# The fourth sequence's key norms made inside the quantised network, with GpSimd taking row work there, and a new order in the opening of the first cross attention

## The chip, the cores and the metric

The kernel runs on 1 core of one Trainium2 chip. The metric is device time in microseconds (us) of one execution. The engines are named as the profile names them: PE is TensorE, DVE is VectorE, ACT is ScalarE, POOL is GpSimd, SP is SyncE, which issues most DMAs.

## The reference, cut to what matters

A decoder of two layers works on 8 sequences of 256 tokens and width 256; a context of 8 x 1601 rows of width 128 feeds both cross attentions. Three of its six parts are touched:

```python
# first cross attention (16 heads of 16): main keys and 16 last keys ("dca"), both normed per head
k_dca = _ln(kv_dca[:, :, 0], kn_dca_w, kn_dca_b)
q = _ln((x @ Wq + bq).reshape(b, s1, H, HD), qn_w, qn_b)
k = _ln(kv[..., :HD], kn_w, kn_b)
ctx = _attn(qT, k, v) + _attn(qT, k_dca, v_dca)
return ctx @ Wo + bo
...
# quantised network: two linears, activations rounded to 8 bits, weights to -1, 0, 1
xn = rmsnorm(x, g); scale = 127.0 / max(abs(xn)); xq = clip(round(xn * scale), -128, 127) / scale
gate, v = split(bitlinear(x, w_gate, g_gate)); z = bitlinear(gate * sigmoid(gate) * v, w_down, g_down)
...
# second cross attention (16 heads of 128)
q = rmsnorm(q, gq); k = rmsnorm(k, gk)
attn = softmax(einsum('bqhd,bkhd->bhqk', q, k) * scale); out = einsum('bhqk,bkhd->bqhd', attn, v)
```

## The kernel before, in words

The parts run one after the other, each as a block of five instruction lists, one for each engine, written out by hand; an engine works its list in order, and waits are waits on semaphores. Nothing reorders it. x stays in SBUF as 16 tiles of 128 rows (`k.x`).

**First cross attention (`cross_attention_0`, tiles xa_).** It works through 8 sequences and, in each, 4 groups of 4 heads, with 13 key tiles each. A software pipeline prepares the keys of group n+3, the key columns of group n+2 and the row maxima of group n+1 beside the scores of group n. Before its loop stands an opening that fills this pipeline, in this order on DVE: wait for all 41 weight and bias loads (L754, `weights`); clear `va` (L757); centre the weights (L766 to L768); write the ones that mask the last keys through `qst`, PE and `kf` into the key columns (L774 to L786); fold the value bias into `bo` through PE (L787 to L790); then the rows of sequence 0 (`rows`, `row_norm`), its queries (`take_queries`, `sum_queries`), the keys of group 0 (`take_keys`, `sum_keys`), the splitting of queries into three bf16 parts (`split_queries`, `query_columns`), the splitting of the normed keys (`split_first`, `split_second`), the same for group 1, the keys of group 2, and the 8 maxima of group 0 (`maximum`, L877, L879). POOL norms queries and keys (`norm_queries`, `weigh`, `norm_keys`: a power of -1/2 at L705, then three products and sums). SP issues `w13` and `b13`, the norm's weight and bias, once for each of 12 key tiles (24 loads), and six more halves. PE transposes the key parts to columns in groups of eight transposes (`key_columns`, L1159), which ACT copies out; for group 1 all seven such groups stand ahead of the 8 `fill` products (L1169) that feed the maxima.

**Quantised network (`bit_mlp`, tiles bit_).** Once per run the weights are rounded on DVE (L1899 to L1912) and the moments of all rows taken. Then come 16 tiles of 128 rows. For tile n DVE forms h from the up product's PSUM (L1961), weighs it to hg (L1965), takes the scale of its mean square from ACT's sum (L1967) and the largest hg (L1968), adds the output of tile n-1 to x (L1952), makes the quantised rows of tile n+2 (`rows`: L1943, L1945, L1932 to L1938) and quantises hg to hq (L1932 to L1938). PE transposes the quantised rows, multiplies up and down. ACT makes the squares of h with their sum (`hsq`, L1997), silu (L1988) and the copies from PSUM. POOL does one power of one column per tile (L1889).

**Second cross attention (`cross_attention_1`, tiles xb_).** It works through 8 sequences of 16 heads. In step b, beside the heads of sequence b, 52 key units (`key_unit`, L2534: 128 keys by 4 heads each, squared by ACT at L2410 and summed by DVE at L2300) give the norms `rk` of the keys of sequence b+1, unless that sequence is early: with `EARLY = 2` steps 0 and 1 make none, since the norms of sequences 0 to 2 are made in the experts' part. The norms of sequence 3 are made in step 2. DVE's `rsqrt` (L84 to L92: eleven small instructions) makes a root without POOL.

## Time and profile before

| | us |
|---|---|
| median of 3 runs | 4671.29 (4665.45 to 4672.73) |
| the profiled execution | 4663.75 |
| its span | 4662.0 |
| PE, DVE, ACT, POOL busy | 4070.9, 2951.8, 2625.2, 1082.1 |

The span is one core's time from its first instruction to its last; about 1.75 us of the execution's time lie outside it. Times below are counted from the span's start. A row of the timeline gives the start, the busy time, the engine, the line, the operation, output and inputs, and in brackets the idle time of the engine just before it with what ended it. A row of the windows gives the stretch, its length, the busy time of PE, PE's weight loads, DVE, ACT and POOL with their instructions in brackets, the granted clock of PE (1.00 is 2.4 GHz, 0.5 is 1.2 GHz), and DMA's share and GB/s. Busy shares are means over parts with different limits, so each part is read for itself.

### The profile page before, as it was taken

The page shows a single profiled execution, that of the slowest core. Times are in us where ns is not written, and L with a number is a line of the kernel's source. Part 1 is how long each engine was busy: PE and PEld are TensorE (multiplying, and loading weights), DVE is VectorE, ACT ScalarE, POOL GpSimd, SP SyncE. Part 2 cuts the span into 40 slices and gives each one's busy share as a digit, 9 for nine tenths or more (in the row PEclk, how much of TensorE's full clock was granted, in tenths as well). Part 3 has the DMA queues.
Part 4 walks back from the last instruction along what each step waited for, and adds up shares of the span by engine and source line. Part 5 has one row for each costly group of instructions (what it writes and reads, how often), then busy time and mean ns, then how long its engine had stood idle before and what let it go on. Part 6 is the DMA issues. An engine that isn't in the chain of part 4 may idle for free. (4 is left out here: it accounts for less than half of the span.)

```text
span 4662.0 us, 77368 instructions
## 1 busy us (share of the span) xinstructions
PE 4070.9 (87%) x26947; PEld 2890.5 (62%) x26947; DVE 2951.8 (63%) x5391; ACT 2625.2 (56%) x5477; POOL 1082.1 (23%) x692
## 2 busy tenths in 40 slices
PE   7738999999985699546999999999999999999798
PEld 4424555555543496213787787787777777788644
DVE  4346777777754424776666666666676666666575
ACT  4416777777874424423666666666666666666200
POOL 0035565655613402501000012111121111200000
PEclk9858999999997899766999999999999999999799
DMA  0000000000004288200000000000000000000000
GB/s 24 19 11 8 9 9 9 9 9 2 9 1 153 97 271 269 70 0 15 1 8 8 1 15 1 15 1 8 9 1 15 1 15 1 1 1 1 8 0 18
DMA packets 92256, 130.97 MB, mean 28 GB/s; under 512 B 15016, under 2 KB 80848, under 8 KB 90576
## 3 DMA queue, kind: packets, MB, share of 16 engines
q1 hardware_dynamic: 82704, 101.31, 6.8%
q0 software_dynamic: 9216, 25.18, 1.6%
q8 instruction: 211, 3.46, 0.3%
q14 instruction: 125, 1.02, 0.1%
HBM read 93.42 MB, written 33.03 MB: 27 GB/s over the span
## 5 line engine op out<-in xcount | busy, mean ns | idle before, releaser
L2550 PE MATMUL xb_pS<-xb_qe,xbw_eT 128*128 128x256 f32 x3328 | 845.4, 384 | 35.0 <-ACT xb_qe L2404 29.5
L2618 PEld LDWEIGHTS xb_pV<-xb_eK,xb_sc 128*128 128x128 f32 x6656 | 777.2, 192 | 56.9 <-issue 31.1
L2618 PE MATMUL xb_pV<-xb_eK,xb_sc 128*128 128x129 f32 x6656 | 783.2, 276 | 8.2 <-ACT xb_sc L2475 4.5
L2425 ACT ACTIVATE xb_sc<-xb_pS,xbw_rk 128x256 f32<-128x256 f32 x1536 | 637.9, 471 | 217.9 <-PE xb_pS L2550 200.5
L2550 PEld LDWEIGHTS xb_pS<-xb_qe,xbw_eT 128*128 128x128 f32 x3328 | 589.6, 192 | 143.1 <-issue 39.5
L2371 DVE TENSOR_TENSOR xb_sc<-xb_sc,xb_pM 128x1664 f32<-128x1664 f32 x256 | 471.7, 1884 | 126.4 <-PE xb_pM L2639 125.4
L1065 ACT ACTIVATE xa_probs<-xa_pS 128x512 f32<-128x512 f32 x832 | 453.4, 598 | 72.1 <-PE xa_pS L1196 54.6
L2475 ACT ACTIVATE xb_sc<-xb_sc 128x1664 f32<-128x1664 f32 x256 | 407.4, 1591 | 30.2 <-DVE xb_sc L2371 30.2
L877 DVE TENSOR_REDUCE xa_mpart<-xa_pA 128x1 f32<-128x1024 f32 x256 | 313.2, 1223 | 113.8 <-PE xa_pA L1169 111.5
L2313 DVE TENSOR_TENSOR xb_most<-xb_most,xb_sc 128x768 f32<-128x768 f32 x256 | 244.6, 956 | 209.3 <-ACT xb_sc L2425 206.9
L1207 PE MATMUL xa_pY<-xa_probs,xa_va 128*32 128x256 f32 x3584 | 280.5, 391 | 0.4 <-ACT xa_probs L1065 0.4
L705 POOL TENSOR_TENSOR xa_kr<-xa_kv,keep_minus_half 128x52 f32<-128x52 f32 x32 | 277.3, 8665 | 2.5
L1196 PE MATMUL xa_pS<-xa_qTs,xa_kT 98*128 98x256 bf16 x1664 | 262.9, 274 | 15.4 <-ACT xa_probs L1065 14.9
L2427 ACT ACTIVATE xb_sc<-xb_pS,xb_dead,xbw_rk 128x256 f32<-128x256 f32 x128 | 72.2, 564 | 360.8 <-PE xb_pS L2550 360.8
L2300 DVE TENSOR_REDUCE xb_kss<-xb_sq 128x4 f32<-128x512 f32 x260 | 177.8, 684 | 144.5 <-ACT xb_sq L2410 137.8
L2534 PE MATMUL xb_pS<-xbw_wk,xbw_eT 128*128 128x512 f32 x520 | 265.7, 593 | 0.0
L994 ACT ACTIVATE xa_kT<-xa_pT 96x1024 bf16<-96x1024 bf16 (+1 forms) x224 | 215.4, 962 | 34.5 <-PE xa_pT L1159 29.0
L2245 POOL TENSOR_TENSOR xb_kss<-xb_kss,xb_eps 128x16 f32<-128x16 f32 x65 | 14.2, 218 | 946.1 <-DVE xb_kss L2300 946.1
L1196 PEld LDWEIGHTS xa_pS<-xa_qTs,xa_kT 98*128 98x128 bf16 x1664 | 142.0, 97 | 132.2 <-ACT xa_probs L1065 59.3
L2410 ACT ACTIVATE xb_sq<-xb_pS 128x512 f32<-128x512 f32 x324 | 193.0, 596 | 54.6 <-PE xb_pS L2534 47.5
L2246 POOL TENSOR_TENSOR xbw_rk<-xb_kss,keep_minus_half 128x16 f32<-128x16 f32 x65 | 188.8, 2905 | 5.1
L2253 POOL TENSOR_TENSOR xb_qss<-xb_qss,xb_eps 128x8 f32<-128x8 f32 x32 | 6.6, 205 | 754.7 <-DVE xb_qss L2295 754.7
(482 smaller groups left out, 7047.0 us busy)
## 6 DMA issues: line engine op xcount, KB each, us to landing
exp_wa<-in_moe_w13T SPq DMA_DIRECT2D x64, 352.0 KB, 4.5
expert_in<-route_zeros SPq DMA_DIRECT2D x4, 2048.0 KB, 20.0
exp_xs<-expert_in SPq DMA_DIRECT2D x64, 128.0 KB, 3.5
expert_out<-exp_yo SPq DMA_DIRECT2D x64, 128.0 KB, 3.7
xbw_eT<-in_ctxT SPq DMA_DIRECT2D x8, 800.5 KB, 4.4
xa_eT<-in_ctxT SPq DMA_DIRECT2D x8, 792.5 KB, 4.1
xb_eK<-in_ctx_rows SPq DMA_DIRECT2D x8, 768.0 KB
exp_wb<-in_moe_w2T SPq DMA_DIRECT2D x64, 88.0 KB
```

The costliest lines, as they stand in the source:

```text
L705: chain.link(nc.gpsimd.tensor_tensor(kr[:, :], kv[:, :], k.minus_half[:, 0:KT * G], ALU.pow))
L877: nc.vector.tensor_reduce(mpart[:, t, i, 0:1], pA[:, :, :].rearrange("p a n -> p (a n)"), AX.X, ALU.max).then_inc(a_free, 1)
L1065: nc.scalar.activation(probs[:, (g * KT + kt) % 2 * 2 + half, :], pS[:, half, :], ACT.Exp, scale=SCALE).then_inc(probs_ready, 1)
L1196: last = pe.matmul(pS[:, half, a * S:(a + 1) * S], kT[:, g, 2 * half + a, kt * P:kt * P + P], qTs[:, g % 2, 2 * half + a, :], start=True, ...
L1207: last = pe.matmul(pY[PAD * i:PAD * i + PAD, lo:lo + S], va[:, g, slot, i, :], pr, start=slot in (0, KT), stop=slot >= KT - 1, tile_positi ...
L2313: chain.link(nc.vector.tensor_tensor(most[:, :, :], most[:, :, :], sc[:, par, 3 + 3 * part:6 + 3 * part, :], ALU.max))
L2371: nc.vector.tensor_tensor(z, z, pM[:, 1, t * P:(t + 1) * P].unsqueeze(1).to_broadcast([P, KT, P]), ALU.subtract).then_inc(sub_ready, 1)
L2425: ins = nc.scalar.activation(dst, src, ACT.Copy, scale=r)
L2475: nc.scalar.activation(z, z, ACT.Exp).then_inc(probs_ready, 1)
L2534: pe.matmul(pS[:, at_, :], eT[:, par, t * P:t * P + P], wk[:, g * C:(g + 1) * C], start=True, stop=True).then_inc(filled, 1)
L2550: last = pe.matmul(pS[:, at_, (kt % 2) * S:(kt % 2) * S + S], eT[:, epar, kt * P:kt * P + P], qe[:, par, :], start=True, stop=True)
L2618: last = pe.matmul(pV[:, t, 0:HD + 1], sc[:, sp_, kt, t * P:(t + 1) * P], eK[:, par, kt, 0:HD + 1], start=kt == 0, stop=kt == KT - 1)
```

## The change

1. Opening of the first cross attention. `w13` and `b13` are loaded once and copied over the key tiles by DVE (four copies each), so 41 loads become 19. DVE no longer waits for the loads at its start: the ones in `qst`, the rows of sequence 0, the clearing of `va` and the key columns of ones come first, then the wait, then the centring. The norm of group 0's keys moves from POOL to DVE (`rsqrt` with the new tile `room`, then three products and sums), and group 0's keys are split before the queries are. The value bias goes through PE behind the projection of group 1's keys. On PE the seven groups of group 1's key columns stand between the first seven `fill` products.
2. Quantised network. PE projects, ACT squares and sums, the 52 key units of sequence 3: 20 (`AHEAD`) before the first tile, then two in each of the 16 tiles, through one PSUM bank (`pN`). POOL makes xg (two instructions), the rounding of xq (three) and hg (one) in place of DVE; DVE keeps the largest values, the scales and the rounding of hg. The tile loops of PE and ACT are written out. The context of sequence 3 is loaded with the other weights (`eX`).
3. Second cross attention. `EARLY` is 3, so step 2 makes no key units; the root over sequence 3's 128 x 208 sums is made by DVE's `rsqrt` in head 2 of step 0.

```diff
@@ first cross attention @@
-                for t in range(KT - 1):
-                    rows(w13[:, t, :], knwd)
-                    rows(b13[:, t, :], knbd)
+                rows(w13[:, 0, :], knwd)
+                rows(b13[:, 0, :], knbd)
...
+                row_root(0)
                 pool.wait_ge(centred, 1)
-                row_root(0)
                 norm_queries(0)
-                for m in range(3):
+                third(0)
+                for m in (1, 2):
                     weigh(m)
                     norm_keys(m)
...
-                dve.wait_ge(weights, 16 * LOADS)
                 dve.wait_ge(masks, 2)
...
                 rows(0)
                 row_norm(0)
+                chain.link(nc.vector.memset(va[:, :, :, :, :], 0.0))
...
+                dve.wait_ge(weights, 16 * LOADS)
...
                 sum_keys(0)
+                dve.wait_ge(summed, 1)
+                chain.link(nc.vector.tensor_tensor(kv[:, :], kv[:, :], eps[:, :], ALU.add))
+                rsqrt(nc, chain, kr[:, :], kv[:, :], room[:, :])
+                chain.link(nc.vector.tensor_tensor(kw[:, :, :, :], kk[:, :, :, :], w13[:, :, :].unsqueeze(2).to_broadcast([P, KT, G, HD]), ALU.mult))
+                dve.sem_inc(kw_ready, 1)
+                chain.link(nc.vector.tensor_tensor(fl(kw[:, :, :, :]), fl(kw[:, :, :, :]), bcast(kr[:, :], HD), ALU.mult))
+                nc.vector.tensor_tensor(kw[:, :, :, :], kw[:, :, :, :], b13[:, :, :].unsqueeze(2).to_broadcast([P, KT, G, HD]),
+                                        ALU.add).then_inc(z_ready, 1)
+                split_first(0, 1)
+                split_second(0)
                 split_queries(0, 0, 8)
...
                 project_all(2)
-                for i in range(7):
-                    key_columns(1, 1, i, 13 + i + 1)
-                pe.wait_ge(consts, 2)
+                pe.wait_ge(consts, 4)
                 for f in range(FILLS):
+                    if f < 7:
+                        key_columns(1, 1, f, 13 + f + 1)
                     fill(0, 0, f, 0)
                     fill(0, 0, f, 1)
@@ quantised network @@
+                def weigh(n, a):
+                    chain.link(nc.gpsimd.tensor_tensor(xg[:, a, :], k.x[:, n, :], mv[:, n, 0:1].to_broadcast([P, D]), ALU.subtract))
+                    nc.gpsimd.tensor_tensor(xg[:, a, :], xg[:, a, :], g1[:, :], ALU.mult).then_inc(xg_ready, 1)
+                def quantise_rows(n, a):
...
+                    chain.link(nc.gpsimd.tensor_tensor(z, z, inv[:, a:a + 1].to_broadcast([P, D]), ALU.mult))
+                    chain.link(nc.gpsimd.tensor_scalar(z, z, MAGIC, MAGIC, ALU.add, ALU.subtract))
+                    nc.gpsimd.tensor_scalar(xq[:, a, :], z, 127.0, -128.0, ALU.min, ALU.max).then_inc(xq_ready, 1)
...
                 def step(n, a):
+                    chain.restart()
+                    if not final(n, 2):
+                        weigh(n + 2, a)
+                    pool.wait_ge(h_ready, n + 1)
...
+                    nc.gpsimd.tensor_tensor(hg[:, a, :], h[:, a, :], g2[:, :], ALU.mult).then_inc(hg_ready, 1)
                     pool.wait_ge(ms2_ready, n + 1)
                     nc.gpsimd.tensor_tensor(rs2[:, a:a + 1], ms2[:, a:a + 1], k.minus_half[:, 0:1], ALU.pow).then_inc(rs2_ready, 1)
+                    if not final(n, 2):
+                        quantise_rows(n + 2, a)
...
+                        for j in range(4):
+                            at = u // 4 * w.H + 4 * (u % 4) + j
+                            last = nc.scalar.activation(junk[:, u % 2, j, :], bank(u)[:, j * P:(j + 1) * P], ACT.Square, accum_out=w.kss[:, at:at + 1])
+                        last.then_inc(unit_summed, 1)
...
+                        pe.matmul(bank(u), w.eX[:, t * P:t * P + P], w.wk[:, g * 512:(g + 1) * 512], start=True, stop=True).then_inc(unit_filled, 1)
@@ second cross attention @@
-    EARLY = 2
+    EARLY = 3
...
+                        if h == 2 and isinstance(b, int) and b == 0:
+                            chain.link(nc.vector.tensor_scalar(w.kss[:, :], w.kss[:, :], HD * EPS, None, ALU.add))
+                            rsqrt(nc, chain, rk[:, w.slot(3), :, :].rearrange("p t h -> p (t h)"), w.kss[:, :], kroom[:, :])
```

How the lists stand now at three places. On DVE in the opening, behind the sum over group 0's squared keys (xa_kv); xa_q and xa_qst are the queries and their bf16 parts, xa_kw the normed keys, xa_kst their parts. Before:

```order
L852 TENSOR_REDUCE xa_kv<-xa_sqk 128x52
L823 CAST xa_qst<-xa_q 128x2x8x16
L824 TENSOR_TENSOR xa_sqq<-xa_q,xa_qst 128x2x128
L825 CAST xa_qst<-xa_sqq 128x2x8x16
L826 TENSOR_TENSOR xa_qst<-xa_sqq,xa_qst 128x2x8x16
L828 COPY xa_qst<-xa_qst 128x2x8x16 x3
```

Now, from the end of the root (xa_kr) on:

```order
L91 TENSOR_TENSOR xa_room<-xa_room,xa_kv 128x52
L92 SCALAR_TENSOR_TENSOR xa_kr<-xa_room,xa_kr 128x52
L921 TENSOR_TENSOR xa_kw<-xa_kk,xa_w 128x832
L923 TENSOR_TENSOR xa_kw<-xa_kw,xa_kr 128x832
L924 TENSOR_TENSOR xa_kw<-xa_kw,xa_b 128x832
L828 CAST xa_kst<-xa_kw 128x52x16
L830 TENSOR_TENSOR xa_rest<-xa_kw,xa_kst 128x832
L834 CAST xa_kst<-xa_rest 128x52x16
L836 COPY xa_kst<-xa_kst 128x52x16
L788 CAST xa_qst<-xa_q 128x2x8x16
L789 TENSOR_TENSOR xa_sqq<-xa_q,xa_qst 128x2x128
```

The norm of the keys, which no list but POOL's held, now stands on DVE, and the split of the keys ahead of that of the queries. On PE in the opening, from the projection of group 1's keys (xa_pK) on; 52 transposes of xa_kst are seven groups of key columns. Before:

```order
L1141 MATMUL xa_pK<-xa_wkv,xa_eT 128x128 x13
L1143 MATMUL xa_pK<-xa_wdca,xa_eT 64x128
L1159 MATMUL xa_pT<-keep_ident_bf,xa_kst 96x128 x52
L1141 MATMUL xa_pK<-xa_wkv,xa_eT 128x128 x13
L1143 MATMUL xa_pK<-xa_wdca,xa_eT 64x128
L1159 MATMUL xa_pT<-keep_ident_bf,xa_kst 96x128 x52
L1169 MATMUL xa_pA<-xa_kT,xa_qT 128x512 x2
L1169 MATMUL xa_pB<-xa_kT,xa_qT 128x512
```

Now:

```order
L1146 MATMUL xa_pK<-xa_wkv,xa_eT 128x128 x13
L1148 MATMUL xa_pK<-xa_wdca,xa_eT 64x128
L1254 MATMUL xa_pA<-keep_ident,xa_y 128x128 x2
L1258 MATMUL xa_pA<-xa_wo,xa_yT 128x256 x2
L1164 MATMUL xa_pT<-keep_ident_bf,xa_kst 96x128 x52
L1146 MATMUL xa_pK<-xa_wkv,xa_eT 128x128 x13
L1148 MATMUL xa_pK<-xa_wdca,xa_eT 64x128
L1164 MATMUL xa_pT<-keep_ident_bf,xa_kst 96x128 x8
L1174 MATMUL xa_pA<-xa_kT,xa_qT 128x512 x2
L1174 MATMUL xa_pB<-xa_kT,xa_qT 128x512
```

The bias (L1254, L1258) moved ahead of group 0's columns, and group 1's columns are dealt out among the fills. On ACT, one tile of the quantised network, from the squares of h on. Before:

```order
L1997 ACTIVATE bit_hsq,bit_ss<-bit_h 128x704
L1988 ACTIVATE bit_sg<-bit_pY,bit_dq 128x704
L1984 ACTIVATE bit_xqT<-bit_pX 128x256
L2003 ACTIVATE bit_hqT<-bit_pH 128x640
L2004 ACTIVATE bit_hqT<-bit_pH 64x128
```

Now:

```order
L2071 ACTIVATE bit_hsq,bit_ss<-bit_h 128x704
L2061 ACTIVATE bit_sg<-bit_pY,bit_dq 128x704
L2057 ACTIVATE bit_xqT<-bit_pX 128x256
L2052 ACTIVATE bit_junk,xbw_kss<-bit_pN 128x128 x4
L2078 ACTIVATE bit_hqT<-bit_pH 128x640
L2079 ACTIVATE bit_hqT<-bit_pH 64x128
L2052 ACTIVATE bit_junk,xbw_kss<-bit_pN 128x128 x4
```

Two key units, of four squares each, came in, one ahead of the copy of the transposed hq and one behind it, which is ahead of the next tile's squares of h.

## Rows read from the trace of the kernel before

**Rows 1.** Windows of two steps of the second cross attention, and of the quantised network.

```profile
2716.45:2997.26 280.81, 277.07 (x1598) 222.62 (x1597) 191.66 (x272) 188.39 (x358) 47.90 (x34) 1.00 0.02 7
...
2459.19:2716.45 257.26, 238.96 (x1492) 203.04 (x1493) 158.81 (x221) 158.42 (x306) 7.34 (x8) 1.00 0.02 7
...
1953.00:2146.00 193.00, 83.25 (x322) 34.33 (x322) 155.55 (x409) 45.86 (x96) 8.81 (x16) 0.59 0.00 0
```

**Rows 2.** Windows of the same stretch for the key units' line L2534 alone.

```profile
2716.45:2997.26 280.81, 53.15 (x104) 18.76 (x104) 1.00 0.02 7
```

**Rows 3.** Timeline of POOL and SP at the opening of the first cross attention.

```profile
217.71 0.19 POOL L689 TENSOR_TENSOR xa_live<-xa_live_main,xa_live_dca 128x1 f32<-128x1 f32 x1
...
221.41 0.46 SPq L644 DMA_DIRECT2D xa_w<-in_xa_kn_w  x1
...
235.97 0.60 SPq L644 DMA_DIRECT2D xa_b<-in_xa_kn_dca_b  x1
```

**Rows 4.** Timeline of DVE, from the end of the loads to the rows.

```profile
245.34 6.03 DVE L757 MEMSET xa_va<- 128x7168 f32 x1 [32.70 <-issue]
...
261.87 1.36 DVE L774 MEMSET xa_qst<- 128x1568 uint32 x1 [0.39 <-DVE xa_qnw L773]
...
274.35 0.42 DVE L787 COPY xa_yT<-xa_pA 128x256 f32<-128x256 f32 x1
...
277.57 0.89 DVE L796 BATCH_NORM_STATS2 xa_stats<-keep_x 128x6 f32<-128x256 f32 x2
```

**Rows 5.** Timeline of DVE, queries to the first maximum of group 0.

```profile
285.78 0.69 DVE L810 TENSOR_TENSOR xa_q<-xa_pT,xa_bq 128x512 f32<-128x512 f32 x1 [5.06 <-PE xa_pT L1122]
...
298.77 0.86 DVE L823 CAST xa_qst<-xa_q 128x256 bf16<-128x256 f32 x1
...
312.34 0.59 DVE L863 CAST xa_kst<-xa_kw 128x832 bf16<-128x832 f32 x1 [3.00 <-POOL xa_kw L708]
312.97 1.03 DVE L865 TENSOR_TENSOR xa_rest<-xa_kw,xa_kst 128x832 f32<-128x832 f32 x1
...
314.95 0.42 DVE L844 TENSOR_TENSOR xa_kk<-xa_pK,xa_bkv 128x256 f32<-128x256 f32 x1
...
338.82 0.59 DVE L863 CAST xa_kst<-xa_kw 128x832 bf16<-128x832 f32 x1 [12.84 <-POOL xa_kw L708]
...
364.89 1.22 DVE L877 TENSOR_REDUCE xa_mpart<-xa_pA 128x1 f32<-128x1024 f32 x1 [12.44 <-PE xa_pA L1169]
```

**Rows 6.** Timeline of PE, first and last of group 0's seven groups of columns.

```profile
323.25 1.09 PE L1159 MATMUL xa_pT<-keep_ident_bf,xa_kst 128*96 128x128 bf16 x8
...
336.86 0.66 PE L1159 MATMUL xa_pT<-keep_ident_bf,xa_kst 128*96 128x128 bf16 x4 [1.11 <-ACT xa_kT L994]
```

**Rows 7.** Timeline of POOL and DVE side by side, in the opening and in the loop.

```profile
297.55 1.93 POOL L699 TENSOR_TENSOR xa_kw<-xa_kk,xa_w 128x832 f32<-128x832 f32 x1
...
469.32 8.66 POOL L705 TENSOR_TENSOR xa_kr<-xa_kv,keep_minus_half 128x52 f32<-128x52 f32 x1
...
472.59 0.28 DVE L823 CAST xa_qst<-xa_q 128x256 bf16<-128x256 f32 x1
```

**Rows 8.** Timeline of DVE in the quantised network: first h, one tile, last h.

```profile
1989.48 0.95 DVE L1961 SCALAR_TENSOR_TENSOR bit_h<-bit_pY,bit_dq,bit_sg 128x704 f32<-128x704 f32 x1 [3.79 <-ACT bit_sg L1988]
...
2040.55 0.15 DVE L1967 TENSOR_SCALAR bit_ms<-bit_ss 128x1 f32<-128x1 f32 x1 [0.87 <-ACT bit_hsq L1997]
...
2042.32 0.48 DVE L1943 SCALAR_TENSOR_TENSOR bit_xg<-keep_x,bit_mv,bitw_g 128x256 f32<-128x256 f32 x1 [0.19 <-DVE keep_x L1952]
...
2045.27 0.21 DVE L1932 TENSOR_SCALAR bit_am<-bit_am,bit_rs 128x1 f32<-128x1 f32 x1
...
2135.39 0.95 DVE L1961 SCALAR_TENSOR_TENSOR bit_h<-bit_pY,bit_dq,bit_sg 128x704 f32<-128x704 f32 x1 [0.17 <-ACT bit_sg L1988]
```

**Rows 9.** One line's or tile's instructions: count, then nanoseconds shortest, median, longest.

```profile
L1766 ACT ACTIVATE comb_junk<-comb_pN x208: 268/278/424, 1824.8 to 1929.8; 128x128 f32<-128x128 f32 x104
L90 DVE SCALAR_TENSOR_TENSOR comb_room<-xbw_rk x9: 374/375/376, 1817.7 to 1947.2; 128x208 f32<-128x208 f32 x9
```

More of the change, by code:

```diff
@@ new lines, in _ @@
+                root = float(HD) ** 0.5
+                chain.link(nc.vector.tensor_scalar(qnw[:, :], qnw[:, :], root, None, ALU.mult))
+                dve.sem_inc(centred, 1)
+                chain.link(nc.vector.tensor_tensor(bv[:, 0, :], bv[:, 0, :], bv[:, 1, :], ALU.add))
+                for z in (w13, b13):
+                    for lo, hi in ((1, 2), (2, 4), (4, 8), (8, KT - 1)):
+                        chain.link(nc.vector.tensor_copy(z[:, lo:hi, :], z[:, 0:hi - lo, :]))
+                    chain.link(nc.vector.tensor_scalar(z[:, KT - 1, :], z[:, KT - 1, :], live[:, 0:1], None, ALU.mult))
@@ L913, in _ @@
+                chain.link(nc.vector.tensor_scalar(w13[:, :, :], w13[:, :, :], root, None, ALU.mult))
+                bvs = bv[:, 0, :].rearrange("p (h m d) -> p h m d", h=H, m=2)[:, :, 1, :]
+                nc.vector.tensor_copy(y[:, 0, :, :], bvs).then_inc(consts, 1)
                 take_queries(2)
@@ L2001, in step @@
                         rows_T(n + 2, a)
+                    sums(units(n, 0))
                     act.wait_ge(hqT_psum, n + 1)
@@ L2004, in step @@
                     nc.scalar.activation(hqT[0:iw[-1], a, IC - 1, :], pHb[0:iw[-1], (IC - 1) * P:IC * P], ACT.Copy).then_inc(hqT_ready, 1)
-                tiles(act, step)
+                    sums(units(n, 1))
+                for n in range(NT):
+                    step(n, n % 2)
             @block.tensor
@@ L2050, in step @@
                     ins.then_inc(z_psum, 1)
-                tiles(pe, step)
+                for n in range(NT):
+                    step(n, n % 2)
 class CrossWeights:
```

213 lines of the change are left out of this document (126 added, 87 removed).

## The prediction

> **What bounds the kernel now.** I read the windows first, since no engine is full in every part. In step 2 of the second cross attention PE is busy 277.07 us of 280.81; step 1, the same work without key units, takes 257.26 us [rows 1]. The reader is to see that the units stand on the bound there: line L2534 alone holds 104 passes, two for each of the 52 units, and 53.15 us of PE [rows 2]. In the quantised network DVE is the bound: busy 155.55 of 193.00 us, where PE has 83.25 and POOL 8.81, at a mean clock of 0.59 [rows 1]. In the opening of the first cross attention no engine is full; there I read the timeline as a chain. DVE stands still for 32.70 us until 245.34, while POOL's masks are ready at 217.71 + 0.19 = 217.9 and SP issues loads until 235.97 [rows 3, 4]. The chain ends in the first maximum at 364.89, which waited 12.44 us for PE [rows 5]: the loop behind it begins when that is done.
>
> The sum is made against the profiled execution (4663.75 us, 1.75 of them outside the span), which lies 7.5 below the median of 4671.29; savings are then taken off the median.
>
> **Opening, −38.6.** DVE begins at 217.9. Loads: 22 fewer of them, and issues from 221.41 to 235.97 stand about 0.49 apart [rows 3], so the last issue comes 10.5 earlier, at 225.5; it took 245.34 − 235.97 = 9.4 from the last issue to DVE's start, so the weights are there at about 235. DVE's work ahead of the new wait is the ones and their columns (274.35 − 261.87 = 12.5), the clearing of `va` 6.03, and the rows with their norm, about 3.2: 217.9 + 21.7 = 239.6 [rows 4]. So the wait costs nothing; if the loads came as late as before, at 245.3, it would cost 6.
>
> - Queries taken: 245.34 to 274.35 is 29.0 of work, which now runs from 217.9; with 3.2 for the rows, about 2 for the eight copies of `w13` and `b13`, and 1 less for a wait on PE that has cover now, 250.8, where it was 285.78 [rows 4, 5]: 35.0 earlier.
> - Group 0's keys: their squares are summed where the cast of the queries began, 298.77 − 35.0 = 263.8 [rows 5]. The norm on DVE costs three products of 832 elements at 1.03 [rows 5] to 1.07 and twelve small root steps at about 0.23 (the step on 128x208 takes 0.375, one column 0.15 [rows 8, 9]): 6.0. The split begins at 269.8, where it was 312.34: 42.5 earlier.
> - The split takes 314.95 − 312.34 = 2.6, to 272.4. The splitting of the queries, which stood ahead, took from 298.77 to 312.34 − 3.00 = 309.34 [rows 5]; less 0.6, by which its first cast was held (below), 10.0. POOL's norm of the queries runs beside it: I add 1.3 for casts held, bounded by 0 and by POOL's 1.93 for one product [rows 7]. The next keys are taken at 272.4 + 11.3 + 1.2 = 284.9, not 314.95: 30.05 earlier.
> - Group 1's keys would by that be normed 30 earlier, at 308.8. PE is late next: the bias now stands behind group 1's projection and waits for DVE's `yT` behind the sums of those keys, about 11 after they are taken (295.9), takes about 2.5, as from 274.35 to the rows at 277.57 with DVE's share off [rows 4], and group 0's seven groups of columns follow, 337.5 − 323.25 = 14.3 [rows 6]: 298.4 + 14.3 = 312.7. Group 1's split begins there, not at 338.82: 26.1 earlier.
> - From that split to the moment that the first maximum could begin was 364.89 − 12.44 − 338.82 = 13.6: 326.3. Its wait of 12.44 was for group 1's columns, which stood whole ahead of the fills; between fills they fill gaps in which PE waits for DVE's maxima, as one group of eight takes 1.09 on PE [rows 6] and one maximum 1.22 on DVE [rows 5]. 364.89 − 326.3 = 38.6.
>
> Bounds: 6 less (late weights, or fills that run at the pace of columns and copies), to −32.5; without PE's wait for the bias and POOL's hold, −43.
>
> **Second cross attention, −22.5.** Step 2 becomes a step 1: 280.81 − 257.26 = 23.55 less [rows 1]. The root over 128x208 comes into step 0: eleven or twelve steps of at most 0.41 [rows 9], 4.9 of DVE, which is not the bound in such a step (158.81 of 257.26 busy [rows 1]); I take 1. Bounds −18.6 (all of it on the path) and −23.5.
>
> **Quantised network, about 0.** h comes every (2135.39 − 1989.48) / 15 = 9.73 us [rows 8], and that pitch is DVE's list.
> - It leaves: making and rounding the rows, 2042.32 to 2045.27, 2.95 [rows 8]. The product hg stays beside it, on POOL, about 0.7 off DVE, but then DVE waits for POOL's 704 elements (1.93 / 832 x 704 = 1.65 [rows 7]); I count these even.
> - It comes, first: the scale of the mean square already waits 0.87 for ACT's squares of h [rows 8], and ACT now has a key unit's four squares ahead of them: 4 x 0.278 = 1.1 [rows 9], with what is left of the unit's product 1.3.
> - It comes, second: POOL now works beside DVE's casts and scalar operations. Of this the trace shows two cases. In the opening a cast of 256 elements took 0.86 beside POOL's product, which ended at 297.55 + 1.93 = 299.48, and 0.28 elsewhere [rows 5, 7]: held by 0.6 until POOL was done. In the loop the same cast took its 0.28 in the middle of POOL's power of 8.66 [rows 7]. POOL's seven instructions per tile are products and their like, nearer the first case. DVE has three scalar operations over 704 elements per tile, each held by one POOL instruction of 256 elements (about 0.6): 1.7.
>
> Pitch 9.73 − 2.95 + 1.3 + 1.7 = 9.8. Sixteen tiles +1; a later start +1.5 (the last of the twenty units ahead, 20 x 1.1 = 22, which run beside DVE's rounding of weights) and a tail +1.3; the first and last tiles, which make no rows beside others, −4: 0. POOL's one-input scalar operations are nowhere in the trace; above the nothing of a free slot lie two rows: the product, 2.3 ns an element, 0.6 for 256, and the power, 8660 / 52 = 167 ns an element, 43 us for 256 [rows 7]. I take 0.5, by the product, since addition and minimum are of its kind; the other end is a rival below. Bounds: −24 with no hold (pitch 8.1 and the same ends), +16 with the units' product at twice its 1.02 [rows 2], since the clock here is nearer 0.5 than 1 [rows 1] (pitch 10.8).
>
> On the hold there is a rule. The Trainium skill, SBUF — State Buffer, Who interferes with whom, says that a copy, cast or scalar operation of DVE in its two-port mode and an instruction of GpSimd lock each other out for the whole instruction, whichever issues first. The cast at 298.77 agrees, the one at 472.59 does not. By the rule the pitch is 9.8, without it 8.1; it speaks against moving row work to GpSimd.
>
> **Sum.** −38.6 − 22.5 + 0 = −61.1: 4663.75 becomes 4602.7, and on the median 4671.29 − 61.1 = **4610**.
>
> **Rivals.**
> 1. POOL holds nobody, as during the power [rows 7], and the rows' 2.95 count in full: the network gains 24, 4610 − 24 = 4586. Against it: the cast held in the opening [rows 5]. Chance 0.18.
> 2. The units take back what they release: at the lower clock their product and the squares ahead of those of h stretch the tile to 10.8, +16: 4626. For it: the clock of 0.59 [rows 1]. Against: PE is busy 83 of 193. Chance 0.12.
> 3. The change does not do in the opening what it says: loads still end the wait, or the fills run no faster between columns: 6 less, 4616. For it: only 4.6 lie between the weights at 235 and their use at 239.6. Chance 0.05.
> 4. POOL becomes the bound of the network. Two one-input scalar operations of 256 elements stand in each tile; at the power's price (43 us) 2 x 43 x 16 = 1370 more, about 5980. It decides from a pitch of 9.8 + 61 / 16 = 13.6, where the whole gain is gone: that is about 2.8 us for one such operation, 11 ns an element, five times the product's. For it: only that the trace has no such row and that the power is so slow. Against: the products [rows 7]. Chance 0.07, of which 0.04 slower and 0.03 near no change.
>
> The forecast has the other 0.58.
>
> **Range and chances.** The bounds add up to −43 − 23.5 − 24 = −90.5 and −32.5 − 18.6 + 16 = −35.1: 4581 to 4636; the runs shown spread over 7.3, so I go 4 further at each end: 4577 to 4640. This takes in the forecast and rivals 1 to 3. No change to be told by measurement is within 0.2%, 9.3 us. Faster 0.93, same 0.03, slower 0.04.
>
> **What would show it.** Right, in the profile after: DVE begins near 218 without the 32.70; group 0's split near 270, the first maximum near 326; step 2 as long as step 1, about 257; h every 9.8 us, with DVE's scalar operations over 704 elements lengthened to the ends of POOL instructions; squares of h that wait behind a unit's. The opening is wrong if DVE still waits for `weights`, or if the fills stand further apart than before; the hold, if those operations keep their length and h comes every 8.1; the whole prediction, if h comes every 13 us or more behind POOL.

## The result, and the profile after

| | before | the change |
|---|---|---|
| median of 4 runs, us | 4669.0 (4665.45 to 4672.73) | 4615.9 (4610.60 to 4617.41) |
| the profiled execution, its span | 4663.75, 4662.0 | 4615.55, 4613.8 |

The ratio of the change to before is 0.9884, with a 95% interval from 0.9867 to 0.9901: 53.1 us less by the medians, where 61.1 was forecast (4610; measured 4615.9). The two profiled executions are 48.2 apart, since that of before lies 5 below its median, so the pieces below are to be read against 48.2.

Cut at the same events in both profiles, the span falls into five pieces, each from the first instruction of one row to that of the next:

| piece | before | the change | difference | forecast |
|---|---|---|---|---|
| start to the first exponential of the first cross attention | 388.6 | 348.4 | -40.2 | -38.6 (to the first maximum) |
| its loop, to the last exponential | 1004.0 | 1008.7 | +4.7 | 0 |
| experts, to the first xg of the quantised network | 587.4 | 586.1 | -1.3 | 0 |
| quantised network, to the first exponents of the second cross attention | 204.2 | 212.3 | +8.1 | 0 |
| second cross attention, to the sparse experts | 2180.7 | 2161.3 | -19.4 | -22.5 |

One profile of each kernel stands behind this table. In two more profiles of the change (change_again and change_beside, below) the loop took 1006.1 and 1005.6, the quantised network 210.8 and 210.7, and the second cross attention 2159.5 and 2157.7: a difference of 2 or 3 us in one of these pieces can belong to the execution.

The opening, timeline of DVE and of one POOL instruction in the change, beside [rows 4, 5, 7]:

```profile
217.71 1.36 DVE L876 MEMSET xa_qst<- 128x1568 uint32 x1 [5.66 <-POOL xa_live L689]
...
240.55 0.69 DVE L899 TENSOR_REDUCE xa_hm<-xa_wq 128x32 f32<-128x512 f32 x1
...
251.94 0.69 DVE L775 TENSOR_TENSOR xa_q<-xa_pT,xa_bq 128x512 f32<-128x512 f32 x1 [0.17 <-PE xa_pT L1127]
...
262.98 1.02 DVE L817 TENSOR_REDUCE xa_kv<-xa_sqk 128x52 f32<-128x832 f32 x1 [1.37 <-ACT xa_sqk L1027]
...
270.24 0.59 DVE L828 CAST xa_kst<-xa_kw 128x832 bf16<-128x832 f32 x1
...
272.59 1.95 POOL L713 TENSOR_TENSOR xa_kst<-xa_rest,xa_kst 128x832 bf16<-128x832 f32 x1 [8.78 <-DVE xa_kst L834]
...
272.84 1.85 DVE L788 CAST xa_qst<-xa_q 128x256 bf16<-128x256 f32 x1
...
285.52 0.42 DVE L809 TENSOR_TENSOR xa_kk<-xa_pK,xa_bkv 128x256 f32<-128x256 f32 x1 [1.12 <-PE xa_pK L1146]
...
312.82 0.59 DVE L828 CAST xa_kst<-xa_kw 128x832 bf16<-128x832 f32 x1 [13.29 <-PE xa_pT L1164]
...
326.37 1.22 DVE L842 TENSOR_REDUCE xa_mpart<-xa_pA 128x1 f32<-128x1024 f32 x1
```

DVE begins at 217.71, and no wait for loads is left in its list: the centring at 240.55 waits for nothing. Queries taken at 251.94, split of group 0 at 270.24, next keys at 285.52, group 1's split at 312.82 behind PE, first maximum at 326.37, without the 12.44 that it waited before. The cast at 272.84 takes 1.85 in place of 0.28 [rows 7]: it ends at 274.69, when POOL's subtraction (272.59 + 1.95 = 274.54) is done.

One tile of the quantised network in the change, timeline of PE, ACT, DVE and POOL, beside [rows 8]:

```profile
2054.49 0.95 DVE L2020 SCALAR_TENSOR_TENSOR bit_h<-bit_pY,bit_dq,bit_sg 128x704 f32<-128x704 f32 x1 [0.41 <-DVE bit_hq L2037]
...
2056.18 0.72 ACT L2078 ACTIVATE bit_hqT<-bit_pH 128x640 bf16<-128x640 bf16 x1
2056.36 1.13 PE L2108 MATMUL bit_pN<-xbw_wk,xbw_eX 128*128 128x512 f32 x2 [0.46 <-ACT bit_junk L2052]
...
2057.52 0.28 ACT L2052 ACTIVATE bit_junk<-bit_pN 128x128 f32<-128x128 f32 x1 [0.49 <-PE bit_pN L2108]
...
2058.53 0.81 ACT L2071 ACTIVATE bit_hsq<-bit_h 128x704 f32<-128x704 f32 x1
...
2059.46 0.15 DVE L2027 TENSOR_SCALAR bit_ms<-bit_ss 128x1 f32<-128x1 f32 x1 [2.54 <-ACT bit_hsq L2071]
...
2061.91 0.59 DVE L2035 TENSOR_SCALAR bit_hg<-bit_hg,bit_inv 128x704 f32<-128x704 f32 x1
2062.08 0.67 POOL L1934 TENSOR_SCALAR bit_xq<-bit_xg 128x256 bf16<-128x256 f32 x1
2062.53 0.60 DVE L2036 TENSOR_SCALAR bit_hg<-bit_hg 128x704 f32<-128x704 f32 x1
...
2062.83 0.77 POOL L1924 TENSOR_TENSOR bit_xg<-keep_x,bit_mv 128x256 f32 x1
...
2062.99 2.02 PE L2108 MATMUL bit_pN<-xbw_wk,xbw_eX 128*128 128x512 f32 x2
2063.16 0.82 DVE L2037 TENSOR_SCALAR bit_hq<-bit_hg 128x704 bf16<-128x704 f32 x1
```

h is done at 2055.44, but its squares begin at 2058.53: ACT first copies hq's columns, then squares the tile's second key unit, whose product PE could begin only at 2056.36, when the first unit's squares had emptied the one bank of PSUM that both units use. The row at 2062.99 is the product of the next tile's first unit: 2.02 for what takes 1.13 at 2056.36, as PE's granted clock is 0.50 there (1.2 GHz, window 2062.90 to 2065.10) and 1.00 (2.4 GHz) from 2056.30 to 2058.60. So DVE waits 2.54 us for the scale of the mean square, 0.87 before. DVE's three operations over hg take 0.59, 0.60 and 0.82: 2.01 together, where they take 1.64 in the kernel without POOL's help (no_pool_help, below).

Windows of the change: the quantised network, then steps 0 to 2 of the second cross attention, beside [rows 1]:

```profile
1943.00:2116.60 173.60, 111.92 (x381) 46.49 (x382) 98.05 (x256) 82.19 (x367) 97.67 (x112) 0.74 0.00 1
...
2155.50:2432.60 277.10, 252.99 (x1538) 213.70 (x1537) 172.75 (x251) 169.23 (x327) 7.34 (x8) 0.98 0.02 7
...
2432.60:2691.62 259.02, 240.45 (x1493) 204.06 (x1493) 158.87 (x220) 158.44 (x306) 7.34 (x8) 0.99 0.03 7
...
2691.62:2950.56 258.94, 240.64 (x1492) 204.03 (x1493) 158.93 (x221) 158.47 (x306) 7.34 (x8) 0.99 0.02 7
```

In the quantised network no engine is busy throughout: PE 111.92, DVE 98.05, ACT 82.19, POOL 97.67 of 173.60 us. What bounds it is a chain that passes through all four. Step 2 now takes 258.94, not 280.81.

### The profile page after: what moved, and what is told of

The parts are those of the page before. It is cut to its first block and busy times, and to the rows that moved or that the text cites. A ratio compares the mean times of both kernels' runs of the same rounds, so it can differ in the third digit from the quotient of the medians.

```text
span 4613.8 us, 77667 instructions
## 1 busy us (share of the span) xinstructions
PE 4085.1 (89%) x26947; PEld 2892.8 (63%) x26947; DVE 2899.6 (63%) x5296; ACT 2652.0 (57%) x5841; POOL 1116.3 (24%) x757
## 5 line engine op out<-in xcount | busy, mean ns | idle before, releaser
L2650 PE MATMUL xb_pS<-xb_qe,xbw_eT 128*128 128x256 f32 x3328 | 850.8, 386 | 37.5 <-ACT xb_qe L2502 31.8
L2394 DVE TENSOR_REDUCE xb_kss<-xb_sq 128x4 f32<-128x512 f32 x208 | 142.3, 684 | 117.2 <-ACT xb_sq L2508 111.2
L2634 PE MATMUL xb_pS<-xbw_wk,xbw_eT 128*128 128x512 f32 x416 | 212.6, 593 | 0.0
L2339 POOL TENSOR_TENSOR xb_kss<-xb_kss,xb_eps 128x16 f32<-128x16 f32 x52 | 11.3, 218 | 756.3 <-DVE xb_kss L2394 756.3
L2508 ACT ACTIVATE xb_sq<-xb_pS 128x512 f32<-128x512 f32 x272 | 162.0, 596 | 46.7 <-PE xb_pS L2634 40.2
L844 DVE TENSOR_REDUCE xa_mpart<-xa_pB 128x1 f32<-128x512 f32 x256 | 174.2, 680 | 0.0
```

The costliest lines, as they stand in the source:

```text
L2650: last = pe.matmul(pS[:, at_, (kt % 2) * S:(kt % 2) * S + S], eT[:, epar, kt * P:kt * P + P], qe[:, par, :], start=True, stop=True)
```

## Experiments

Two theories of the quantised network were set against each other. **A**: the tile is set by ACT's squares of h, which stand behind a key unit. **B**, the prediction's sum: by DVE's scalar operations, which POOL holds for 1.7 us per tile, that is, makes wait until its own instruction ends. The rest takes the opening apart. Times are medians; ratios are to the kernel before, run beside them: 4664.91 beside the first four, 4664.37 beside both_orders, change_again and loads_back, 4664.44 beside the last two. Where the table says one run, the kernel was executed once, and its profile is what counts (before took 4663.04 beside the three in the middle).

| | us | ratio, 95% interval | h every |
|---|---|---|---|
| units_between | 4581.58 | 0.9818, 0.9805 to 0.9832 | 7.84 |
| units_back | 4596.69 | 0.9852, 0.9837 to 0.9868 | 7.48 |
| no_pool_help | 4642.38 | 0.9948, 0.9935 to 0.9962 | 11.85 |
| old_opening | 4653.63 | 0.9971, 0.9958 to 0.9983 | 10.00 |
| bias_early | 4614.61 | one run | |
| columns_whole | 4628.54 | one run | |
| pool_norm | 4620.14 | one run | |
| both_orders | 4559.46 | 0.9772, 0.9759 to 0.9785 | 7.80 |
| change_again | 4618.43 | 0.9903, 0.9888 to 0.9918 | 9.89 |
| loads_back | 4617.43 | one run | |
| units_back_again | 4595.32 | 0.9844, 0.9830 to 0.9857 | 7.48 |
| change_beside | 4616.47 | 0.9894, 0.9879 to 0.9910 | 9.88 |

The pitch of h is (last start - first start) / 15; for the change (2104.6 - 1954.3) / 15 = 10.02, before 9.73.

**units_between.** PE's list, and ACT's in the same way:

```diff
                     if not final(n, 1):
                         up(n + 1, 1 - a)
+                    project(units(n, 0))
                     if not final(n, 2):
                         rows_T(n + 2, a)
-                    project(units(n, 0))
+                    project(units(n, 1))
                     pe.wait_ge(hq_ready, n + 1)
...
                     ins.then_inc(hqT_psum, 1)
-                    project(units(n, 1))
```

> The changed kernel with the two key units of a tile moved: PE projects the first behind the up product and the second behind the transposes of the quantised rows, both ahead of the transposes of hq; ACT squares both ahead of the copy of hq's columns, so that nothing of a unit stands between that copy and the squares of h. Theory A (the tile is set by ACT's squares of h, which stand behind a unit's product and four squares: the mean square's scale waits 2.54 us on DVE): the squares of h begin some 1.5 us earlier, h comes every 8.5 to 8.9 us in place of 10.0, about 22 us less, 4594. Theory B (the tile is set by DVE's scalar operations, held by POOL for 1.7 us per tile, as the prediction summed it): the same work on every engine, no change beyond 5 us, 4616.

Timeline of one tile, DVE and ACT, with PE's product for its first unit:

```profile
2048.35 1.02 PE L2108 MATMUL bit_pN<-xbw_wk,xbw_eX 128*128 128x512 f32 x2
...
2051.32 0.95 DVE L2020 SCALAR_TENSOR_TENSOR bit_h<-bit_pY,bit_dq,bit_sg 128x704 f32<-128x704 f32 x1 [0.41 <-DVE bit_hq L2037]
...
2052.79 0.72 ACT L2079 ACTIVATE bit_hqT<-bit_pH 128x640 bf16<-128x640 bf16 x1
...
2053.53 0.79 ACT L2071 ACTIVATE bit_hsq<-bit_h 128x704 f32<-128x704 f32 x1
...
2054.45 0.15 DVE L2027 TENSOR_SCALAR bit_ms<-bit_ss 128x1 f32<-128x1 f32 x1 [0.70 <-ACT bit_hsq L2071]
```

4581.58: the same work on every engine, other lists, and 34 us less than the change's 4615.9 (31 to 40 by the ratios to before, with the change at its 0.9884, 0.9894 or 0.9903). The squares of h begin 1.26 behind its end, not 3.09, and DVE's wait falls from 2.54 to 0.70. A holds, B falls. The pitch gained more than A gave (7.84, not 8.5 to 8.9). How much of that is the order alone is not separated: with the units moved, PE's product for the first unit takes 1.02 in place of 2.02, and the granted clock of the part is 0.87 (1944.6 to 2085.0) where it was 0.74.

**units_back.** Steps of the second cross attention and their units as before; the quantised network without units:

```diff
-                    project(units(n, 0))
                     pe.wait_ge(hq_ready, n + 1)
...
-                    sums(units(n, 0))
                     act.wait_ge(hqT_psum, n + 1)
...
-    EARLY = 3
+    EARLY = 2
```

> The changed kernel with the 52 key units of sequence 3 made where they were before, in step 2 of the second cross attention, and none in the quantised network; GpSimd's row work and the new opening stay. Second cross attention: 21.9 more (step 2 back from 258.9 to 280.8), less 1 to 2 for the root in step 0. Quantised network: theory A, without units the squares of h follow the copy of hq's columns at once, the scale of the mean square no longer waits, h comes every 7.5 to 8.0 us: 33 us less, in all about 4604. Theory B, the holds of 1.7 per tile stay and only the 1.3 of the units go: h every 8.7 to 8.9, 18 us less, in all about 4619.

```profile
2042.51 0.95 DVE L2007 SCALAR_TENSOR_TENSOR bit_h<-bit_pY,bit_dq,bit_sg 128x704 f32<-128x704 f32 x1 [0.41 <-DVE bit_hq L2024]
...
2043.42 0.26 ACT L2054 ACTIVATE bit_hqT<-bit_pH 64x128 bf16<-64x128 bf16 x1
2043.58 0.78 ACT L2047 ACTIVATE bit_hsq<-bit_h 128x704 f32<-128x704 f32 x1
...
2047.73 0.70 DVE L2022 TENSOR_SCALAR bit_hg<-bit_hg,bit_inv 128x704 f32<-128x704 f32 x1
...
2048.47 0.82 DVE L2023 TENSOR_SCALAR bit_hg<-bit_hg 128x704 f32<-128x704 f32 x1
...
2049.32 0.93 DVE L2024 TENSOR_SCALAR bit_hq<-bit_hg 128x704 bf16<-128x704 f32 x1
```

In this timeline of one tile the squares of h follow the copy of hq's columns at once, 0.12 behind the end of h. The pitch is 7.48, so two units cost 10.02 - 7.48 = 2.54 in a tile of the change. The quantised network takes 172.7 us from its first xg to the first exponents of the second cross attention, 39.6 less than in the change; the second cross attention takes 2181.3, 20.0 more. The kernel that leaves the units where they were looks the faster one: 0.9852 (0.9837 to 0.9868) against 0.9884 (0.9867 to 0.9901), but on another chip; units_back_again and change_beside below are the two on one chip. The three operations over hg take 0.70, 0.82 and 0.93: 2.45, which is 0.81 more than without POOL, in this tile.

**no_pool_help.** DVE's list for xg, its rounding and hg as before, POOL with the power alone:

```diff
-                    if not final(n, 2):
-                        weigh(n + 2, a)
...
-                    nc.gpsimd.tensor_tensor(hg[:, a, :], h[:, a, :], g2[:, :], ALU.mult).then_inc(hg_ready, 1)
                     pool.wait_ge(ms2_ready, n + 1)
                     nc.gpsimd.tensor_tensor(rs2[:, a:a + 1], ms2[:, a:a + 1], k.minus_half[:, 0:1], ALU.pow).then_inc(rs2_ready, 1)
-                    if not final(n, 2):
-                        quantise_rows(n + 2, a)
```

> The changed kernel with the row work of the quantised network back on DVE (xg, rounding of the rows, hg) and only the power on POOL; the key units stay where the change put them, and so does the opening. Theory A: DVE's list has its 2.95 us of rows again and no longer the holds of about 0.4 that the trace of the change shows, with the units still ahead of the squares of h: h every 11.9 to 12.5 us, about 30 more, 4646. Theory B: POOL's help is worth only 2.95 - 1.7 = 1.25 per tile: h every 11.3, about 19 more, 4635.

```profile
2069.95 0.15 DVE L1998 TENSOR_SCALAR bit_ms<-bit_ss 128x1 f32<-128x1 f32 x1 [3.16 <-ACT bit_hsq L2039]
...
2075.50 0.58 DVE L1967 TENSOR_SCALAR bit_hg<-bit_hg,bit_inv 128x704 f32<-128x704 f32 x1
2076.11 0.53 DVE L1968 TENSOR_SCALAR bit_hg<-bit_hg 128x704 f32<-128x704 f32 x1
2076.68 0.53 DVE L1969 TENSOR_SCALAR bit_hq<-bit_hg 128x704 bf16<-128x704 f32 x1
```

In this timeline of one tile DVE waits 3.16 for the scale of the mean square, and its three operations take 0.58, 0.53 and 0.53. The pitch is 11.85: POOL's help is worth 1.83 of a tile with units, and 9.73 - 7.48 = 2.25 of one without. That is just under A's 11.9 to 12.5 and 0.55 above B's 11.3, which put the help at 1.25. Units alone, without the help, would have made the quantised network 2.12 per tile slower than before (11.85 - 9.73).

**old_opening.** `cross_attention_0` of before, the rest of the change:

```diff
                 chain = Chain(dve, dve_chain)
+                dve.wait_ge(weights, 16 * LOADS)
                 dve.wait_ge(masks, 2)
+                chain.link(nc.vector.memset(va[:, :, :, :, :], 0.0))
...
-                dve.wait_ge(weights, 16 * LOADS)
```

> The changed kernel with the first cross attention as it was before; the quantised network and the second cross attention as changed. Theory A and the prediction: the opening's 38.5 us come back in full, since the loop behind it is the same: first maximum at 364.9, 4654. Rival: part of them is given back behind the opening (the loop of the change was 4.7 us longer than before in the two profiles, at a granted clock of 0.97 to 0.99 in three of its sequences): 4650 or less, and this kernel's loop then is as fast as before's.

4653.63; the first maximum begins at 365.7 (364.89 before), and the loop takes 1004.2 (1004.0 before, 1008.7 in the change). So 39 us come back by the profiles (span 4652.7 against 4613.8; 32 to 41 by the ratios to before), and the rival has a little: of the 41.1 by which the first exponential comes later (389.5, not 348.4), 4.5 is gone at the end of the loop. The other kernels with the new opening had loops of 1004.6 to 1007.3.

**bias_early.** On PE the bias's four instructions moved from behind `project_all(1)` to behind `project_all(0)`; on DVE:

```diff
                 for j in range(NJ):
                     take_keys(0, 0, j)
+                dve.wait_ge(const_psum, 2)
+                chain.link(nc.vector.tensor_copy(yT[:, :, 0:P], pA[:, 0, 0:DC * P].rearrange("p (c n) -> p c n", c=DC)))
+                dve.sem_inc(consts, 1)
                 sum_keys(0)
```

> The changed kernel with the value bias taken through PE behind the projection of group 0's keys (its copy on DVE ahead of the sum over their squares, its sum behind the first columns of the queries) in place of behind the projection of group 1's. Theory A (two waits end almost together: group 1's split stands behind PE's columns at 312.8, which wait for the bias, and behind POOL's norm, whose last product ends at 309.4 in the change's profile): the columns begin about 5 us earlier, and group 1's split begins at 309.4 to 310, the first maximum at about 323, 3.4 less than 326.4. Theory B (PE's wait for the bias is the whole of it, as the prediction counted): split at 307.8, first maximum at 321.2, 5.2 less. In the time, 3 to 5 us, which one look can't tell; it is read from the profile.

```profile
266.32 1.02 DVE L817 TENSOR_REDUCE xa_kv<-xa_sqk 128x52 f32<-128x832 f32 x1 [0.55 <-ACT xa_sqk L1028]
...
312.75 0.59 DVE L828 CAST xa_kst<-xa_kw 128x832 bf16<-128x832 f32 x1 [12.86 <-POOL xa_kw L708]
...
326.31 1.21 DVE L842 TENSOR_REDUCE xa_mpart<-xa_pA 128x1 f32<-128x1024 f32 x1
```

This execution reached the opening later, so the timeline is read from the sum over group 0's squares: first maximum 326.31 - 266.32 = 59.99 behind it, 326.37 - 262.98 = 63.39 in the change. 3.4 less, and the split's releaser is now POOL's last product: A to the tenth. Two waits had ended 3.4 apart. (Other executions with the change's opening lists had 62.4 to 64.4 here.)

**columns_whole.**

```diff
+                for i in range(7):
+                    key_columns(1, 1, i, 13 + i + 1)
                 pe.wait_ge(consts, 4)
                 for f in range(FILLS):
-                    if f < 7:
-                        key_columns(1, 1, f, 13 + f + 1)
```

> The changed kernel with the seven groups of group 1's key columns whole ahead of the fills, as before, in place of between them. Theory A, as the prediction had it: the first fill waits for seven groups at 2.2 us, the first maximum begins 12 to 14 us later (339 to 340 for 326.4) while the maxima follow one another no faster, so that the loop begins 11 to 13 later. Rival: the groups cost the same between the fills, the maxima behind them come at a pace of 1.9 in place of 2.35, and the loop begins less than 8 us later.

```profile
266.50 1.02 DVE L817 TENSOR_REDUCE xa_kv<-xa_sqk 128x52 f32<-128x832 f32 x1 [1.37 <-ACT xa_sqk L1027]
...
342.42 1.23 DVE L842 TENSOR_REDUCE xa_mpart<-xa_pA 128x1 f32<-128x1024 f32 x1 [12.44 <-PE xa_pA L1174]
...
358.89 1.23 DVE L842 TENSOR_REDUCE xa_mpart<-xa_pA 128x1 f32<-128x1024 f32 x1 [0.53 <-PE xa_pA L1174]
```

75.92 behind the sum: 12.5 later, with the same 12.44 of waiting for PE as before [rows 5]. The eight maxima then come every 2.35, (358.89 - 342.42) / 7; in the change they begin 2.34, 2.35, then four times 1.92 to 1.93, and at last 2.36 apart. The first exponential, at 366.2, comes 14.3 later behind the sum than in the change (348.4).

**pool_norm.** DVE's five lines of the norm of group 0 left out, and on POOL:

```diff
-                for m in (1, 2):
+                for m in range(3):
                     weigh(m)
                     norm_keys(m)
```

> The changed kernel with the norm of group 0's keys on POOL, as before, and the split of the keys still ahead of that of the queries. Theory A (the norm on DVE shortens the path by POOL's 13.4 to 14.5 us less its own 6.0): the split of group 0 begins at about 278.6 in place of 270.2, and first maximum and loop 8.4 later, 4624. Rival (the later list has slack at PE's bias and columns that takes up part): the first maximum less than 5 later.

The split of group 0 begins 279.63 - 263.81 = 15.82 behind the sum (7.26 in the change), the first maximum 71.06 behind it: 7.7 later, A, with 0.9 of 8.6 taken up on the way.

**loads_back.**

```diff
-                rows(w13[:, 0, :], knwd)
-                rows(b13[:, 0, :], knbd)
+                for t in range(KT - 1):
+                    rows(w13[:, t, :], knwd)
+                    rows(b13[:, t, :], knbd)
...
-                    for lo, hi in ((1, 2), (2, 4), (4, 8), (8, KT - 1)):
-                        chain.link(nc.vector.tensor_copy(z[:, lo:hi, :], z[:, 0:hi - lo, :]))
```

> The change with w13 and b13 loaded for each key tile again (41 loads in place of 19) and without the eight copies on DVE; everything else of the new opening stays. Theory A, the prediction's sum for late weights: the last load is issued 10.5 later, DVE waits for the weights 5 to 6 us ahead of its centring, gets 2 back for the copies, and the first maximum comes 3 to 4 later. Rival (DVE's own list is long enough to cover 41 loads): no wait, and the first maximum 2 earlier for want of the copies.

```profile
219.32 1.36 DVE L877 MEMSET xa_qst<- 128x1568 uint32 x1 [5.67 <-POOL xa_live L690]
...
244.16 0.69 DVE L900 TENSOR_REDUCE xa_hm<-xa_wq 128x32 f32<-128x512 f32 x1 [2.15 <-DMA xa_b<-in_xa_kn_dca_b]
...
266.92 1.02 DVE L818 TENSOR_REDUCE xa_kv<-xa_sqk 128x52 f32<-128x832 f32 x1 [1.37 <-ACT xa_sqk L1026]
...
327.91 1.21 DVE L843 TENSOR_REDUCE xa_mpart<-xa_pA 128x1 f32<-128x1024 f32 x1
```

DVE waits 2.15 for the last load, not 5 to 6, and the first maximum begins 108.6 behind DVE's start, as in the change (108.7). Neither case as written: DVE's list ahead of the wait is almost as long as 41 loads. The 2 us are not gone, though. The sum over group 0's squares begins 47.6 behind DVE's start (45.3 in the change), since PE's products for the queries wait for the centring, and the copies that DVE is spared stood beside them. What comes back lies behind that sum, where PE ran faster in this execution; its second product of eight for group 1's keys, here and in the change:

```profile
290.42 1.13 PE L1145 MATMUL xa_pK<-xa_wkv,xa_eT 128*128 128x128 f32 x8 [0.98 <-DVE xa_kk L810]
```

```profile
286.46 2.05 PE L1146 MATMUL xa_pK<-xa_wkv,xa_eT 128*128 128x128 f32 x8 [0.98 <-DVE xa_kk L809]
```

The granted clock was 0.73 from 286.92 to 301.92, and 0.50 in the stretch of the change that answers to it (282.98 to 297.98). So the 22 loads saved are worth about 2 us up to that sum; what they are worth at the loop this run does not settle.

**change_again.**

> The change itself once more, on the chip of this call: 0.9884 of the kernel before, some 53 us less. If the stretches at a granted clock of 0.95 to 0.99 in the first cross attention's loop belong to the change, they stand at the same sequences again; if they belong to the execution, at others, or not at all.

0.9903 (0.9888 to 0.9918): the intervals of the two overlap, and 0.9884 lies just below this one. Its loop takes 1006.1. The longer stretches of the loop are partly the execution's: from one sequence's row statistics on DVE to the next's, the change takes 131.2, 132.5 and 130.9 us in the second, fifth and sixth stretch (129.2 to 129.6 before), here the second and fourth, 131.2 and 130.9. The second is long in the other kernels with the new opening too (130.8 to 131.0), and not in old_opening or loads_back (129.4 each).

**units_back_again and change_beside.** The kernels of units_back and of the change, on one chip.

> units_back once more, on one chip with the change, since the two were run apart and their intervals against before only just part. By their profiles (units cost 39.6 in the quantised network and gave 20.0 in the second cross attention) 15 to 20 us less than the change beside it. If that was the chip's, no difference beyond 5.

> The change beside units_back_again: 0.9884 to 0.9903 of before, and 15 to 20 us more than units_back_again; the second stretch of the first cross attention's loop again at 131, if that belongs to the new opening.

4595.32 (4592.19 to 4598.54), a ratio to before of 0.9844 (0.9830 to 0.9857), against 4616.47 (4610.98 to 4621.94) and 0.9894 (0.9879 to 0.9910): 21.2 us less without the units, so it was not the chip. By these two profiles the units cost 39.6 in the quantised network (210.7 against 171.1) and gave 23.6 in the second cross attention (2157.7 against 2181.3). The change's second stretch takes 131.0 here, and its third 130.8: the second goes with the new opening in all its kernels but loads_back; why, stays open.

**both_orders.** The units as in units_between, and the opening's lists rewritten; PE's part:

```diff
                 project_all(0)
-                for i in range(NGR):
-                    query_columns(i, 1 if i < 2 else 2, 3 + i)
-                project_all(1)
...
+                for j in range(3):
+                    project(1, 1, j, 32)
                 for i in range(7):
-                    key_columns(0, 0, i, 6 + i + 1)
-                project_all(2)
+                    key_columns(0, 0, i, 3 + i)
+                    if i == 0:
+                        project(1, 1, 3, 32)
+                    elif i < 5:
+                        project(2, 2, i - 1, 32)
+                query_columns(0, 1, 10)
```

> The units placed as in units_between, and the opening's lists written for what it waits for: the value bias behind group 0's projection; group 1's keys projected and taken while DVE norms group 0; group 1's norm on DVE too; group 0's columns ahead of the queries' and dealt between the projections of groups 1 and 2; the columns of the last three groups of queries and group 1's key columns between the fills. Theory (the opening is a chain of lists, each wait of the change has its own cover): the first maximum 33 to 38 us behind the sum over group 0's squares in place of 63.4, the loop begins 20 to 28 earlier, and with the units 50 to 60 less than the change in all, 4556 to 4566. Rival (POOL's norm of group 2, 13.4 us behind its keys, or the last columns are late next): less than 10 of the opening's gain arrives at the loop, 4572 or more.

```profile
268.38 1.02 DVE L815 TENSOR_REDUCE xa_kv<-xa_sqk 128x52 f32<-128x832 f32 x1
...
305.87 1.21 DVE L840 TENSOR_REDUCE xa_mpart<-xa_pA 128x1 f32<-128x1024 f32 x1
```

4559.46, the fastest kernel here, 59.0 below the change on the same chip (4618.43) and a ratio to before of 0.9772 (0.9759 to 0.9785). The first maximum begins 37.5 behind the sum in this timeline of DVE, 25.9 less than in the change; the first exponential, at 331.8, 63.4 behind it, 22.0 less. The sum itself stands 1.9 later in this list, so counted from DVE's start the loop begins 20.1 earlier: at the lower end of the 20 to 28 expected, and more than the rival's 10.

## Why the prediction held, and where that was luck

By the profiles the gain is 48.2 where 61.1 was summed up: the quantised network gave 8.1 less than forecast, the loop 4.7 and the second cross attention 3.1, the opening and the experts 1.6 and 1.3 more.

- **Opening, -38.6: right**, 38.5 to the first maximum, each link of the chain within 1.1 us: start 217.7 (217.9 forecast), queries taken 251.9 (250.8), split 270.2 (269.8), next keys 285.5 (284.9), PE's columns for group 1 312.8 (312.7), first maximum 326.4 (326.3). Three links were shown by themselves: the columns between the fills 12.5, the norm on DVE 7.7, and that the bias on PE is late next, by 3.4 over POOL. DVE's start ahead of the loads and the order of the two splits were undone only with the rest, in old_opening. Two entries of the sum are loose: the terms for the queries add up to 251.1, not 250.8, and the 1.2 ahead of the next keys has no row behind it (DVE waited 1.12 for PE there). The price of late loads was too high: put at 6, they cost 2.15 of wait and 2.3 at the sum over the squares; beyond that it is open.
- **The loop behind it, put at nothing** without a row: +4.7 here, +2.1 and +1.6 in the change's other two profiles. The second stretch, 1.7 to 1.9 longer in each of them, goes with the new opening; its cause stays open.
- **Second cross attention, -22.5:** measured -19.4, and -21.2 and -23.0 with the other two profiles of the change. Step 2 gave 21.87 of the 22.55 that I worked out; the root in step 0 was taken at 1, and step 0 took 2.1 more (277.10 for 274.99, clock 0.98 for 0.99); step 1, which nothing touches, took 1.8 more at a clock of 0.99. Right in mechanism, and in size within what the executions differ by.
- **Quantised network, 0:** measured +8.1 (+6.6 and +6.5 with the other two profiles). Here two steps failed and cancelled, so that the pitch came out at 10.02 for 9.8 is luck. The term for POOL's hold was 1.7 per tile; the three operations grew by 0.37 in the change, and by 0.81 where the tile is tightest, and they were not lengthened to the ends of POOL's instructions, the sign that the prediction had set for it. The term for the units was 1.3; they cost 2.54. 15 pitches of 0.29 more are 4.4 of the 8.1; the rest is 1.6 at the start (forecast 1.5), 2.1 behind the last h (1.3), without the 4 that I gave back for the first and last tiles. Rivals 1 and 2 were each half of it: POOL holds little (without units the pitch is 7.48), and the units take back what they release, which was put at +16 for the lower clock. The step that I read wrongly is the sentence on ACT, that the squares of h stand behind one unit's squares and the rest of its product: there is one bank for two units, so the second unit's product could not begin before the first's squares had ended, and PE's product, at the clock granted here, took up to 2.08 in place of 1.02. The bound without a hold was also summed wrongly: a pitch of 8.1 with the same ends is 1.7 x 16 = 27 less, not 24, so rival 1 stood at 4583.
- **What was not seen at all** is that the parts pull apart: moving the units costs 39.6 us in the quantised network to gain 20.0 to 23.6 in the second cross attention (21.2 net by the medians on one chip), and POOL's help and the opening paid for it. The sum hid it, because help and units stood in one line that came out at nothing.
- The rival on the slower side did not come: POOL's one-input operations over 256 elements took 1.07 and 0.67, not 43 us, and not the 0.5 that I took either.

On the hold, the cast at 272.84 waited for the end of POOL's subtraction. In the tile of the change the operation at 2062.53 began inside POOL's one-input instruction (2062.08 to 2062.75) and would have ended at 2063.28 had it waited for that end; it ended at 2063.13, 0.07 longer than without POOL. The Trainium skill, SBUF — State Buffer, Who interferes with whom, has the pair of ports that DVE in its two-port mode shares with GpSimd held for the whole instruction: the first case agrees, the second does not, as far as POOL's spans are exact, and by the rule the tile would have come out near B, which units_between and units_back rule out.

## What to carry to other kernels

Work that is moved into a part with idle engines is free only if its own chain (product, bank, squares) ends ahead of what the part's chain waits for next on the same in-order engine: look for the place in each list, not for the idle share. The same two units cost 2.54 us with one of them behind the copy and 0.36 (7.84 - 7.48) with both ahead of it; the second figure has PE's faster products in it. And a change of several parts is costed part by part, with the sign of each, since a sum near zero can hide a part that is better left out.
